# A 16-batch layer sandwich on one core: order of the first loads, of VectorE's first steps, and an early ScalarE table load

## The diff under test

The loads of the layer's own weights come in another order, and x of batches 2 to 7 is loaded before the later layers' weights, batches 8 to 15 after them, without a loop. ScalarE runs one Silu on a spare column as soon as the first moments are taken, before it waits for the weights. On VectorE the moments of x of batch 1 move from the end of `step(-2)` to just behind the moments of `a` of batch 0, and in `step(-1)` the value bias of batch 0 moves from ahead of the moments of `a` of batch 1 to the end of the step, with the wait for the weights and the cast of `ident`.

```diff
--- before.py
+++ after.py
@@ -292,6 +292,7 @@
     ln_x, ln_a, ln_y = Stats(L, "ln_x"), Stats(L, "ln_a"), Stats(L, "ln_y")
 
     weights_in = L.sem("weights_in")
+    warm = L.sb("warm", [P, 1])
     x_in = [L.sem("x_in_even"), L.sem("x_in_odd")]
     a_ok, n2_ok, a_bias_ok = L.sem("a_ok"), L.sem("n2_ok"), L.sem("a_bias_ok")
     nT_mm, nT_ok = L.sem("nT_mm"), L.sem("nT_ok")
@@ -312,13 +313,12 @@
         return N - kt * P
 
     w_loads = [
-        (core.ident[:, :], dram["ident"]),
-        (w_hidden[:, :], dram["W_hidden"]), (w_qk[:, :], dram["W_qk"]),
-        (w_out[:, :, :], dram["W_out"].rearrange("(j p) d -> p j d", p=P)),
-        (keep[:, :], dram["keep"]), (inv_pos[:, :], dram["inv_pos"]),
+        (core.ident[:, :], dram["ident"]), (per_feature[:, :], dram["gau_vectors"]), (w_qk[:, :], dram["W_qk"]),
+        (w_hidden[:, :], dram["W_hidden"]),
         (b_value[:, :], dram["b_hidden"][0:HID].partition_broadcast(P)),
         (b_out[:, :], dram["b_out"].partition_broadcast(P)),
-        (per_feature[:, :], dram["gau_vectors"]),
+        (inv_pos[:, :], dram["inv_pos"]), (keep[:, :], dram["keep"]),
+        (w_out[:, :, :], dram["W_out"].rearrange("(j p) d -> p j d", p=P)),
     ]
     W_IN = 16 * len(w_loads)
 
@@ -330,16 +330,30 @@
         load_x(1, 1)
         for dst, src in w_loads:
             sp.dma_start(dst, src).then_inc(weights_in, 16)
-        core.load_weights(sp)
-        with sp.Fori(1, B // 2) as pair:
-            for u in range(2):
-                sp.wait_ge(x_in[u], 16 * pair)
-                load_x(2 * pair + u, u)
+        for b in range(2, B):
+            if b == B // 2:
+                core.load_weights(sp)
+            sp.wait_ge(x_in[b % 2], 16 * (b // 2))
+            load_x(b, b % 2)
 
     def vector(dve, between=None):
         nc.vector.memset(core.eps[:, :], EPS)
         nc.vector.memset(core.minus_half[:, :], -0.5)
         nc.vector.memset(core.minus_one[:, :], -1.0)
+
+        def add_value_bias(f):
+            dve.wait_ge(value_mm, f + 1)
+            upto(dve, value_ok, f)
+            for j in range(2):
+                last = nc.vector.tensor_tensor(
+                    value_pre[:, 2 * j:2 * j + 2, :],
+                    ps[:, BK_VALUE + j, :].rearrange("p (t h) -> p t h", t=2),
+                    b_value[:, :].unsqueeze(1).broadcast_to([P, 2, HID]), ALU.add)
+            last.then_inc(value_pre_ok, 1)
+
+        def take_input_moments(h, u):
+            dve.wait_ge(x_in[u], 16 + 8 * (h - u))
+            take_moments(core, dve, ln_x, lambda t: x[:, h, t, :], h)
 
         def step(s, u):
             h, g, f, p, gu, fu = s + 3, s + 2, s + 1, s - 1, u, 1 - u
@@ -365,18 +379,13 @@
                 normalize(nc, ln_y, lambda t: z[:, t, :], lambda t: y[:, t, :]).then_inc(z_ok, 1)
             if s == B - 1:
                 between()
-            if live(f):
-                dve.wait_ge(value_mm, f + 1)
-                upto(dve, value_ok, f)
-                for j in range(2):
-                    last = nc.vector.tensor_tensor(
-                        value_pre[:, 2 * j:2 * j + 2, :],
-                        ps[:, BK_VALUE + j, :].rearrange("p (t h) -> p t h", t=2),
-                        b_value[:, :].unsqueeze(1).broadcast_to([P, 2, HID]), ALU.add)
-                last.then_inc(value_pre_ok, 1)
+            if live(f) and live(s):
+                add_value_bias(f)
             if live(g):
                 dve.wait_ge(a_ok, g + 1)
                 take_moments(core, dve, ln_a, lambda t: a[:, gu, t, :], g)
+            if live(h) and s == -2:
+                take_input_moments(h, 1 - u)
             if live(s):
                 dve.wait_ge(gate_ok, s + 1)
                 upto(dve, out_mm, s)
@@ -398,15 +407,15 @@
                 dve.wait_ge(y_ok, s + 1)
                 take_moments(core, dve, ln_y, lambda t: y[:, t, :], s)
 
-            if live(h):
-
-                dve.wait_ge(x_in[1 - u], 16 + 8 * (h - (1 - u)))
-                take_moments(core, dve, ln_x, lambda t: x[:, h, t, :], h)
+            if live(h) and s != -2:
+                take_input_moments(h, 1 - u)
+            if live(f) and not live(s):
+                dve.wait_ge(weights_in, W_IN)
+                add_value_bias(f)
+                nc.vector.tensor_copy(core.ident_bf[:, :], core.ident[:, :])
 
         step(-3, 1)
         step(-2, 0)
-        dve.wait_ge(weights_in, W_IN)
-        nc.vector.tensor_copy(core.ident_bf[:, :], core.ident[:, :])
         run_steps(dve, step, -1, 3, 11, B + 1)
 
     def gpsimd(pool, between=None):
@@ -441,6 +450,8 @@
         run_steps(pool, step, -1, 3, 11, B + 1)
 
     def scalar(act):
+        act.wait_ge(ln_x.moments_done, 1)
+        nc.scalar.activation(warm[:, :], core.eps[:, 0:1], ACT.Silu)
         act.wait_ge(weights_in, W_IN)
 
         def step(s, u):
```

## What the kernel has to compute

```
def gated(x):                      # x is already layernormed once
    normed = layernorm(x) * ln_g + ln_b
    v, gate = split(silu(normed @ W_hidden + b_hidden))
    qk = silu(normed @ W_qk + b_qk)
    q = qk * os_gamma[0] + os_beta[0];  k = qk * os_gamma[1] + os_beta[1]
    attn = square(relu(q @ k.T / (row + 1))), causal
    return ((attn @ v) * gate) @ W_out + b_out + x
x = x + layernorm(gated(layernorm(x)))
x = x + layernorm(channel_mix(layernorm(x)))
x = x + layernorm(causal_attention_16_heads(layernorm(x)))
x = x + layernorm(soft_moe(layernorm(x)))
```

## Where the time went without the edit

| what | value |
|---|---|
| time, median of 3 (lowest to highest) | 1396.57 us (1396.56 to 1397.67) |
| the profiled execution's own time | 1397.29 us |
| span of the profiled execution | 1395.5 us |
| TensorE busy (matmul) | 1282.3 us, 92% |
| TensorE weight loads | 780.6 us, 56% |
| VectorE busy | 1115.4 us, 80% |
| ScalarE busy | 832.8 us, 60% |
| GpSimd busy | 642.7 us, 46% |
| chain that ended last | PE 72%, DVE 12%, issue 5%, DMA 4%, ACT 4%, POOL 3% |
| TensorE busy tenths in 40 slices | `4989899887879999999999999986999999999997` |

### One profiled run, no edit

One profiled execution on the slowest core, in us unless ns is written; L12 is line 12 of the kernel. 1 busy time (PEld: TensorE's weight loads), 2 busy tenths in 40 slices (PEclk: granted clock), 3 DMA queues, 4 the chain that ended last, 5 costly groups with the idle time before them and its releaser, 6 DMA issues.

```text
span 1395.5 us, 30107 instructions
## 1 busy us (share of the span) xinstructions
PE 1282.3 (92%) x10596; PEld 780.6 (56%) x10596; DVE 1115.4 (80%) x3149; ACT 832.8 (60%) x1540; POOL 642.7 (46%) x954
## 2 busy tenths in 40 slices
PE   4989899887879999999999999986999999999997
PEld 2656666665545454444555454433567667666674
DVE  5899998767788999999999998864677777777763
ACT  3444445555358888888888888764444444453543
POOL 3444544566545666666666666452222223222211
PEclk9999999999889999999999999997999999999999
DMA  6000000003223333333333333200000000000000
GB/s 192 27 1 1 1 1 1 3 8 107 79 65 102 108 109 108 110 107 108 109 112 110 112 110 103 64 3 1 1 8 16 9 8 16 9 8 16 9 16 16
DMA packets 61303, 73.03 MB, mean 52 GB/s; under 512 B 5540, under 2 KB 50020, under 8 KB 61156
## 3 DMA queue, kind: packets, MB, share of 16 engines
q1 hardware_dynamic: 61156, 71.13, 17.4%
HBM read 32.77 MB, written 29.36 MB: 45 GB/s over the span
## 4 chain that ended last, share of the span: by engine, by line
PE 72%; DVE 12%; issue 5%; DMA 4%; ACT 4%; POOL 3%; SPq 1%; POOLq 0%; DVEq 0%; ACTq 0%
PE ps L1273 9%; PE ps L1219 6%; PE ps L526 5%; PE ps L1765 4%; PE ps L1813 4%; PE ps L1803 4%; PE ps L1701 4%; PE ps L1791 4%; PE ps L1233 3%; DVE att_stacks L266 3%; PE ps L1714 3%; DMA att_prep<-att_prep 3%; PE ps L503 2%; PE ps L1346 2%; PE ps L513 2%
## 5 line engine op out<-in xcount | busy, mean ns | idle before, releaser
L1133 ACT ACTIVATE att_e<-ps 128x512 f32<-128x512 f32 x640 | 349.1, 602 | 63.5 <-PE ps L1219 58.9
L1085 POOL TENSOR_SCALAR_AFFINE_SELECT att_e<-att_e 128x512 f32<-128x512 f32 (+1 forms) x320 | 174.7, 547 | 205.7 <-ACT att_e L1133 194.7
L1219 PE MATMUL ps<-att_stacks 50*128 50x384 bf16 (+3 forms) x1024 | 215.3, 305 | 13.9 <-ACT att_e L1133 9.3
L1233 PE MATMUL ps<-att_stacks 48*128 48x384 bf16 (+3 forms) x1024 | 209.2, 305 | 8.1 <-DVE att_top L948 3.9
L1273 PE MATMUL ps<-att_e,att_v 128*32 128x256 f32 (+2 forms) x2560 | 207.6, 397 | 7.4 <-POOL att_e L1085 5.8
L945 DVE TENSOR_REDUCE att_top<-ps 128x2 f32<-128x1024 f32 x128 | 155.1, 1215 | 24.5 <-PE ps L1253 22.8
L1219 PEld LDWEIGHTS ps<-att_stacks 50*128 50x128 bf16 x1024 | 70.1, 95 | 164.2 <-issue 72.4
L947 DVE TENSOR_REDUCE att_top<-ps 128x2 f32<-128x768 f32 x128 | 121.6, 950 | 12.6 <-PE ps L1253 11.0
L1475 DVE TENSOR_REDUCE moe_top<-ps 128x1 f32<-128x512 f32 x128 | 84.4, 681 | 13.0 <-PE ps L1694 12.9
L1253 PEld LDWEIGHTS ps<-att_future_bf 64*128 64x128 bf16 x1280 | 73.8, 96 | 23.3 <-issue 1.3
L1253 PE MATMUL ps<-att_future_bf 64*128 64x128 bf16 (+1 forms) x1280 | 83.1, 206 | 0.0
(11 more groups left out here) (204 smaller groups left out, 2920.2 us busy)
## 6 DMA issues: line engine op xcount, KB each, us to landing
att_stacks<-att_laid_out SPq DMA_DIRECT2D x128, 192.0 KB
att_laid_out<-att_prep SPq DMA_DIRECT2D x32, 384.0 KB, 2.9
att_prep<-att_prep SPq DMA_DIRECT2D x64, 128.0 KB, 2.4
att_laid_out<-att_prep SPq DMA_DIRECT2D x32, 256.0 KB, 3.0
x<-in_x SPq DMA_DIRECT2D x16, 256.0 KB, 3.1
att_laid_out<-att_prep SPq DMA_DIRECT2D x32, 128.0 KB, 2.9
out<-x SPq DMA_DIRECT2D x16, 256.0 KB, 2.3
att_stacks<-att_top_row SPq DMA_DIRECT2D x64, 8.0 KB
```

What stands on the lines that cost most here:

```text
L1085: nc.gpsimd.affine_select(blocks, blocks, pattern, ALU.is_ge, 0.0, 0, -1).then_inc(causal_ok, 1)
L1133: nc.scalar.activation(e[:, j, i * N:i * N + N], ps[:, BK_SCORE + i, :], ACT.Exp, scale=DH ** -0.5).then_inc(exp_ok, 1)
L1219: last = nc.tensor.matmul(ps[:, BK_SCORE + i, c:c + N - tile * P], k_stack[rows, u, pair, tile * P:tile * P + P], q_stack[rows, u, pair, t ...
L1233: nc.tensor.matmul(top_bank(n, i)[:, c:c + (qt + 1) * P], q_stack[rows, u, head // 2, qt * P:qt * P + P], k_stack[rows, u, head // 2, 0:(q ...
```

## A guess before measuring

A chain through all engines in the first 42 us was taken as the bound, its shift carrying to the end; 1.3 + 4.4 + 1.7 - 1.2 = 6.2 us faster gave 1390.4 us, 1387.5 to 1393.5 in eight of ten cases.

## On the chip

About level: a run takes 0.48% less time than it did.

| | before | after |
|---|---|---|
| time, median (lowest to highest), 17 runs each | 1397.21 us (1393.25 to 1404.10) | 1391.00 us (1386.46 to 1395.38) |
| ratio after / before | | 0.9952, 95% interval 0.9939 to 0.9966 |
| profiled execution: its own time, span | 1397.29, 1395.5 us | 1387.11, 1385.4 us |

The change made the kernel 6.2 us faster by the medians; the interval allows 4.7 to 8.5 us (of 1397.21 us, 0.34% to 0.61%). The executions of one kernel lie 9 to 11 us apart, so a single profiled execution says little about the whole time.

What follows compares the result with a forecast made beforehand.

Steps and rivals of the forecast that it cites:

- The table load on the chain: ScalarE, between first transposes and first projection: early Silu removes the 1.28 us load, projection starts about 1.3 us sooner.
- TensorE's wait for the second batch: TensorE between gate of batch 0 and transposes of batch 1: idle from 22.30 to 26.73 us removed, 4.4 us.
- The clock behind the gap: First eight score matmuls after TensorE's idle time: granted clock 0.58 should hold without the gap, 1.7 us gained.
- What comes back: Batch 2's moments ahead of batch 0's value bias, ScalarE behind it: TensorE waits after the scores, 1.2 us lost.
- The loads are no term.: Input and weight loads: x of batches 2 to 7 arrives well before it is read, later weights wanted much later.
- The strongest counter-case: Loads compete, value bias grows, first steps keep places, later layer worse: 1397.5 us; chances 0.06 within 0.2%, 0.03 slower.

## Afterwards

### Why the prediction was right, and where its terms were off

The forecast was 1390.4 us and the kernel took 1391.0 us, 6.2 us faster. The main cause is VectorE's new order: it removes a wait of TensorE of 4.4 us in the fill and with it the low clock behind that wait. With that order alone put back, TensorE came to the transposes of the third batch at 40.25 us in place of 34.11 us (41.66 us before the change), 5.65 us of it in the two stretches that the order touches, and the kernel was 0.15% faster than before (ratio 0.9985, 0.9967 to 1.0002), in place of 0.48%. That the forecast fits so closely is partly luck: the interval allows 4.7 to 8.5 us, and in the profiles a wait that came back 0.5 us smaller than forecast is nearly cancelled by a start of TensorE 0.54 us later that was not forecast.

- **The table load on the chain, 1.3 us forecast.** The size of the load was right; that its removal adds to the other gains in full was not. From the first transposes to the first projection it was 3.30 us before and without the early Silu, 2.04 us with it, 1.26 us less. With VectorE's old order all of this reached the third batch's transposes (1.28 us). With VectorE's new order the chain runs through VectorE: two kernels with the new order and the old loads, with and without the early Silu, had their first projection 1.27 us apart and the third batch's transposes at 35.52 and 35.32 us, no gain. With the new loads too, the value bias started 0.56 us behind the value matmuls, while in the same kernel without the early Silu, where VectorE waited for them, it started 0.12 us behind; so about 0.8 us of the 1.26 us counted, by an estimate from these rows, and the rest came back as TensorE's wait behind the scores. In the whole time the early Silu cannot be seen (0.9952 with it, 0.9959 without). The Trainium skill, "ScalarE activation tables: per-element evaluation and per-set limits", section "What a function is on this engine", says that a switch of sets is one load of 1283 ns and that functions of one set need none. The trace agrees: 1.28 us each, two loads in the fill before (for Identity, then for Silu), one after, since the Silu table serves the Identity as well.
- **TensorE's wait for the second batch, 4.4 us forecast.** Right. VectorE had put the value bias, which waits for TensorE, ahead of the second batch's normalization, for which TensorE waited. From the gate of the first batch to the transposes of the second it was 6.33 us before and 1.71 us after, 4.62 us less.
- **The clock behind the gap, 1.7 us forecast.** Right, and shown by itself: with the gap filled by useless matmuls and the wait kept, the granted clock there was 1.00 in place of 0.58 (2.4 GHz all the time in place of 1.2 GHz for part of it), and the stretch from the second batch's transposes to the third's took 13.25 us in place of 14.93 us.
- **What comes back, 1.2 us forecast.** The mechanism was right, the size too large. The moments of the third batch do stand ahead of the value bias, and TensorE does wait for ScalarE after the scores, but 0.46 us; the whole stretch took 13.92 us against 13.25 us without that wait, 0.67 us given back. VectorE came to those moments at 17.88 us, early enough that the value bias started at 19.20 us, only 0.56 us behind the end of the value matmuls (18.64 us). Part of even this is the early Silu's gain handed back: the same kernel without it showed no such wait, and the stretch took 13.51 and 13.35 us in two executions.
- **"The loads are no term."** True of the sum, but the reason was thin. x of the third batch is wanted at about 17.9 us. With all loads in their old place it came at 19.3 us, TensorE waited 2.29 us in place of 0.46 us, and the third batch's transposes started at 35.52 us in place of 34.11 us. The new loads gain nothing on their own; they keep the new order from running into a wait of 1.4 us.
- **What was not forecast: slow first value matmuls.** They took 3.59 us in the profile before and 2.37 us after. The eight profiles of these kernels gave 2.37 to 3.62 us: 2.37, 2.53 and 3.62 us with the early Silu, 2.51 to 3.62 us without it, and both sizes also with either order on VectorE and with either loads. So no part of the change decides it, though one execution of each kernel cannot exclude that a part shifts the odds. The same matmuls take 1.89 us one step later, so the slow ones ran at about half speed, as at 1.2 GHz; the granted clock in the profile reads 1.00 in these windows, so that the clock is the cause is inferred from the durations. The Trainium skill, "TensorE: Matmul & The Clock Gate", section "Part 1: The HAM clock gate (the 'warmup' mystery)", says that the gate's observation runs freely and is not started by the kernel, so the moment of the rise varies between runs. The durations here fit that, with a spread of about 1.2 us.

The start of the third batch's transposes moved by 7.55 us in the pair of profiles, 6.2 us were forecast; the difference is the value matmuls (1.20 us), the smaller give-back (0.5 us) and a wait cut by 0.2 us more than forecast, less a start of TensorE that was 0.54 us later. In the one profile of the changed kernel the last of the nine weights, W_out, ended that start's wait at 12.36 us; in others with the same loads TensorE started at 11.67 and 11.91 us, so the delay is not a fixed price of the new order of loads.

The strongest counter-case, that the first steps keep their places and a later layer falls into a worse phase, did not come: 7.46 us were left at 250 us, and with VectorE's order and the new loads but no early table load the kernel timed 5.7 us faster (0.9959, 0.9944 to 0.9974) where its fill was 5.9 us shorter. One timing does not fit: with VectorE's order alone the third batch's transposes came 6.3 us earlier in the profile (at least 5.3 us without the luck of the value matmuls), and the kernel was only 1.8 us faster by the ratio (0.9971 to 1.0002). Whether its later clock or the late x took the rest was not settled.

### What to carry to other kernels

In the fill of a software pipeline an in-order engine should not hold a step that waits for the slow engine ahead of a step that feeds it: the order that suits the steady state may cost the fill several microseconds. Price such a gap with the slow matmuls behind it (here 4.6 us and 1.7 us), and check that the data of the step moved forward is loaded by then. Do not add up gains read from one chain: once the largest is taken the chain runs elsewhere, and here a table load of 1.28 us, worth its full size before, was worth between nothing and about 0.8 us. Read a gain of half a per cent in the fill itself, at an event that every version has, and split it by stretch, since one stretch differs by 1.2 us and whole executions of one kernel lie 9 us apart.

### What the runs showed of the hardware

- Matmuls that nobody reads can pay: five 128x512 float32 matmuls in a gap of 4.4 us took 1.68 us off the step behind it.
- Over 17 executions of one kernel the mean granted clock lay between 0.969 and 0.976 and the time between 1386.46 and 1395.38 us, the lower clocks broadly with the longer times. Most of the low clock lies far behind the change: between 290 and 440 us it was 0.87 and 0.90 in the two profiles.
- The first matmuls of the kernel ran at about half speed in every profile (the two 128x512 matmuls of the first projection took 2.07 us or more, 1.02 us in a later step), while the granted clock in the profile read 1.00.
- A weight can take long to land at the end of a crowded queue: W_out, with x of two batches issued right behind it, took 6.6 us from issue to landing in the profile after and 5.6 to 5.7 us in others with the same loads, 3.6 us in the profile before.
